# Cross-attention and quantised FFN in one kernel: a new order of each engine's work within a batch, layernorm statistics one pair ahead, and weight preparation four batches later

**Profile.** How to read it: one execution, slowest core, us unless ns; L and a number is a source line. 1 busy time by engine, 2 the same in 40 slices (tenths; PEclk the granted TensorE clock), 3 DMA queues, 4 the chain that set the end, 5 groups by cost and what they waited for, 6 DMA issues and landing times.

```text
span 213.8 us, 7515 instructions
## 1 busy us (share of the span) xinstructions
PE 180.6 (84%) x2886; PEld 119.7 (56%) x2886; DVE 174.7 (82%) x348; ACT 147.5 (69%) x311; POOL 138.2 (65%) x300
## 2 busy tenths in 40 slices
PE   4999999991999988889999899999977966684970
PEld 1357776761677655566676676777753522132760
DVE  3377898874869999999999889898733599997894
ACT  3347797792558666778777787787755999935950
POOL 7755787881777869788786887874322466520882
PEclk9999999999569999999999999999999999998576
DMA  5456566865316542443644444321000000000265
GB/s 147 85 136 113 90 114 104 142 107 96 72 28 101 76 100 54 104 95 71 110 81 99 100 84 67 76 54 29 5 0 3 0 0 0 0 0 3 60 185 150
DMA packets 48979, 15.71 MB, mean 73 GB/s; under 512 B 35824, under 2 KB 48944, under 8 KB 48944
## 3 DMA queue, kind: packets, MB, share of 16 engines
q1 hardware_dynamic: 48944, 15.23, 35.4%
HBM read 4.74 MB, written 2.10 MB: 32 GB/s over the span
## 4 chain that ended last, share of the span: by engine, by line
PE 27%; POOL 26%; DVE 19%; issue 15%; ACT 9%; DMA 1%; POOLq 0%; SPq 0%; ACTq 0%; DVEq 0%
DVE neg_max L820 6%; PE psum L627 5%; PE psum L674 5%; PE psum L618 5%; POOL v_pad L383 5%; PE psum L655 5%; PE psum L740 4%; POOL x L432 4%; ACT ctx_sb L549 4%; POOL q_parts L418 4%; POOL rstd L406 3%; POOL rstd L395 3%; DVE q_norm L848 3%; POOL k_parts L412 2%; DVE gu_round L778 2%
## 5 line engine op out<-in xcount | busy, mean ns | idle before, releaser
L820 DVE TENSOR_REDUCE neg_max<-psum 128x4 bf16<-128x512 f32 x128 | 85.1, 683 | 7.5 <-PE psum L627 7.4
L481 ACT ACTIVATE probs<-psum 128x512 f32<-128x512 f32 x128 | 72.8, 596 | 7.5 <-PE psum L632 7.3
L618 PE MATMUL psum<-ident_b,neg_max 128*128 128x128 bf16 x512 | 51.4, 224 | 6.6 <-DVE neg_max L820 5.3
L632 PE MATMUL psum<-q_stack,k_stack 32*128 32x128 f16 x512 | 51.2, 220 | 0.0
L627 PE MATMUL psum<-k_stack,q_stack 32*128 32x128 f16 x512 | 51.2, 220 | 0.0
L618 PEld LDWEIGHTS psum<-ident_b,neg_max 128*128 128x128 bf16 x512 | 32.1, 99 | 22.9 <-DVE neg_max L820 10.0
L503 ACT ACTIVATE q_parts<-q_norm 128x256 f16<-128x256 f32 x32 | 13.3, 416 | 36.9 <-DVE q_norm L848 36.8
L627 PEld LDWEIGHTS psum<-k_stack,q_stack 32*128 32x128 f16 x512 | 28.8, 94 | 14.7 <-issue 2.1
L655 PE MATMUL psum<-probs,v_pad 128*32 128x128 f32 x1024 | 36.3, 285 | 0.0
L418 POOL TENSOR_TENSOR q_parts<-q_norm,q_parts 128x256 f16<-128x256 f32 x32 | 21.6, 675 | 12.4 <-ACT q_parts L503 12.4
L655 PEld LDWEIGHTS psum<-probs,v_pad 128*32 128x32 f32 x1024 | 27.1, 113 | 3.8 <-issue 0.6
(11 more groups left out here) (85 smaller groups left out, 257.8 us busy)
## 6 DMA issues: line engine op xcount, KB each, us to landing
x_sb<-in_x_dram SPq DMA_DIRECT2D x16, 128.0 KB, 2.4
ctx_sb<-in_ctx_dram SPq DMA_DIRECT2D x16, 128.0 KB, 2.5
out_dram<-x SPq DMA_DIRECT2D x8, 256.0 KB, 2.3
k_stack<-k_parts SPq DMA_TRANSPOSE x32, 2.6
q_stack<-q_parts SPq DMA_TRANSPOSE x32, 2.5
w_dn<-in_L_ffn_w_down_dram SPq DMA_DIRECT2D x1, 176.0 KB, 4.3
w_gu<-in_L_ffn_w_gate_dram SPq DMA_DIRECT2D x1, 128.0 KB, 4.4
w_gu<-in_L_ffn_w_up_dram SPq DMA_DIRECT2D x1, 128.0 KB, 2.4
```

Of the source, the lines that this page charges most:

```text
L481: act.activation(probs[:, pb, (g + 1) % NG, :], col_scores[cb % 3], ACT.Exp, scale=SCALE).then_inc(exped, 1)
L618: pe.matmul(bank[:, t * S:(t + 1) * S], neg_max[:, gs, t:t + 1].to_broadcast([P, P]), ident_b[:, :], start=(t == 0), stop=False, skip_grou ...
L632: return pe.matmul(bank[:, t * S:(t + 1) * S], k_stack[rows_of, number(js, ps) % STACKS, t, :], q_stack[rows_of, number(js, ps) % STACKS, ...
L820: dve.tensor_reduce(neg_max[:, g, :], row_scores[(NG * b + g) % 3].rearrange("q (t k) -> q t k", t=NT), AX.X, ALU.max, negate=True).then_i ...
```

**Old kernel.**

| | before |
|---|---|
| time, median of 2 runs | 214.73 us (214.67 to 214.8) |
| profiled execution | 215.55 us, span 213.8 us |
| TensorE busy | 180.6 us (84%) |
| VectorE busy | 174.7 us (82%) |
| ScalarE busy | 147.5 us (69%) |
| GpSimd busy | 138.2 us (65%) |
| mean granted TensorE clock | 0.942 of full |

**Task.**

```python
def ref(x, ctx, clip_x, clip_down, w_gate, w_up, w_down):      # x, ctx: (32, 128, 128) f32
    # attention, 16 heads of 8; K = V = ctx
    q, k, v = layernorm(x), ctx, ctx
    attn = softmax(einsum('bhqd,bhkd->bhqk', q, k) / sqrt(8))
    x = x + einsum('bhqk,bhkd->bhqd', attn, v)
    # FFN, I = 352, with fake quantisation to 8 bits
    y = layernorm(x)
    s = sigmoid(clip_x) * max(abs(y)) / 127                    # one scale for the whole tensor
    xq = clip(round(y / s), -128, 127) * s
    h = silu(xq @ wq(w_gate).T) * (xq @ wq(w_up).T)            # wq: per row scale, rounded, clipped
    s = sigmoid(clip_down) * max(abs(h)) / 127                 # again one scale
    hq = clip(round(h / s), -128, 127) * s
    return x + hq @ wq(w_down).T
```

**Modification.**

- Weight preparation on VectorE (14 slots, one at the end of each batch) starts at batch 12 and not 8.
- The statistics of x (VectorE) and their power -1/2 (GpSimd) for a pair of batches are computed one pair ahead, into a double buffer; the first pair's come before the loop.
- VectorE: the normalised queries come after row maximum 0 and not 2; the division of the attention output comes ahead of row maximum 3.
- GpSimd: the low halves of k and q come first, then the second layernorm's variance, then the padding of V and the residual.
- ScalarE: the copy of the attention output comes ahead of exponential 0, the high half of q ahead of exponential 2; the copies of the turned weights move from step 32 to step 33, behind the last output copy.
- TensorE: the output of b-2 is turned after group 1 and not 2.

```diff
-        WEIGHTS = 8
+        WEIGHTS = 12
@@ GpSimd
+            def rstd_of(m):
+                if m < NB // 2:
+                    pool.wait_ge(stats1, m + 1)
+                    pool.tensor_scalar(ve1[:, :], bn1[:, m % 2, 2:6:3], 1.0 / D, EPS, ALU.mult,
+                                       ALU.add).then_inc(var1, 1)
+                    pool.wait_ge(var1, m + 1)
+                    wait(pool, q_normed, 2 * (m - 1))
+                    pool.tensor_tensor(rstd1[:, m % 2, :], ve1[:, :], minus_half[:, :], ALU.pow).then_inc(rstd1_done, 1)
             def step(j, p):
-                [V padding]
-                [variance of x, pow -> rstd1, waits stats1 of this pair]
+                [low half of k, low half of q, fill of h]
                 [second layernorm: ve2, rstd2, shift2]
-                [low half of k, low half of q, fill of h]
+                [V padding]
                 [x1 = x + attn]
+                if pa == 0:
+                    rstd_of(ja + 1)
+            rstd_of(0)
@@ ScalarE, step
-                exponential(0)
                 [copy of o_ps to o_sb]
+                if is_batch(j, p, NB + 1):
+                    [copies of the turned weights]
+                exponential(0)
                 [high half of k]
                 exponential(1)
-                exponential(2)
                 [high half of q]
+                exponential(2)
                 exponential(3)
                 [y]
-                if is_batch(j, p, NB):
-                    [copies of the turned weights]
@@ TensorE, step
-                    if g == 2 and exists(jo, po, NB):
+                    if g == 1 and exists(jo, po, NB):
@@ VectorE, step
+            def stats_of(m):
+                if m < NB // 2:
+                    wait_load(dve, x_in, m)
+                    wait(dve, q_normed, 2 * (m - 1))
+                    dve.bn_stats(bn1[:, m % 2, :],
+                                 x_sb[:, 2 * m:2 * m + 2, :].rearrange("t b d -> t d b")).then_inc(stats1, 1)
                 row_max(0)
-                [bn_stats of this pair, if pa == 0]
+                if pa == 0:
+                    stats_of(ja + 1)
+                [q_norm]
                 row_max(1)
                 [bn_stats of x1, largest]
                 row_max(2)
-                [q_norm]
-                row_max(3)
                 [reciprocal, attn]
+                row_max(3)
+            stats_of(0)
```

More of the change, by code:

```diff
@@ L97, in xattn_ffn_kernel @@
         ve1 = sb("ve1", [P, 2], F32)
-        rstd1 = sb("rstd1", [P, 2], F32)
+        rstd1 = sb("rstd1", [P, 2, 2], F32)
         bn2 = sb("bn2", [P, 2, 6], F32)
@@ L374, in step @@
             def step(j, p):
                 b = number(j, p)
[L377 to L386, removed]
@@ L388, in step @@
                 ja, pa = later(j, p, LEAD)
                 a = number(ja, pa)
[L390 to L408, removed]
@@ L426, in step @@
                     pool.wait_ge(h_filled, b - FILL + 1)
+                jc, pc = later(j, p, -4)
+                if p == 0 and exists(jc, pc, NB):
+                    pool.wait_ge(stats2, jc + 1)
+                    pool.tensor_scalar(ve2[:, :], bn2[:, jc % 2, 2:6:3], 1.0 / D, EPS, ALU.mult,
+                                       ALU.add).then_inc(var2, 1)
+                    pool.tensor_scalar(neg_mean2[:, :], bn2[:, jc % 2, 1:5:3], -1.0, 0.0, ALU.mult,
+                                       ALU.add).then_inc(var2, 1)
+                    pool.wait_ge(var2, 2 * jc + 2)
+                    wait(pool, y_done, 2 * jc)
+                    pool.tensor_tensor(rstd2[:, :], ve2[:, :], minus_half[:, :], ALU.pow).then_inc(rstd2_done, 1)
+                    pool.wait_ge(rstd2_done, 2 * jc + 1)
+                    pool.tensor_tensor(shift2[:, :], neg_mean2[:, :], rstd2[:, :], ALU.mult).then_inc(rstd2_done, 1)
+                if exists(j, p, NB):
+                    wait_load(pool, ctx_here, j)
+                    wait(pool, pv_done, b - 1)
+                    vp = v_pad[:, p].rearrange("k (u s) w -> k u s w", s=2)
+                    for s in range(2):
+                        pool.tensor_tensor(
+                            vp[:, :, s, s * DK:(s + 1) * DK],
+                            ctx_sb[:, b, :].rearrange("k (u s d) -> k u s d", s=2, d=DK)[:, :, s, :],
+                            ones_tile[:, 0:D // 2].rearrange("k (u d) -> k u d", d=DK), ALU.mult).then_inc(v_padded, 1)
                 jr, pr = later(j, p, -2)
@@ L490, in step @@
                     act.activation(o_sb[:, :, :].rearrange("r n q -> r (n q)"), o_ps[po], ACT.Copy).then_inc(o_copied, 1)
+                if is_batch(j, p, NB + 1):
+                    act.wait_ge(w_turned, 1)
+                    act.activation(gu_wT[:, :, :, :], w_turn[:, :, :, :], ACT.Copy).then_inc(w_ready, 1)
+                    act.wait_ge(w_turned, 3)
+                    act.activation(dn_wT[:, 0:NCH - 1, :], d_turn[:, 0:NCH - 1, :], ACT.Copy).then_inc(w_ready, 1)
+                    act.activation(dn_wT[0:CH[-1], NCH - 1, :], d_turn[0:CH[-1], NCH - 1, :], ACT.Copy).then_inc(
+                        w_ready, 1)
+                    act.activation(dn_row[:, :], d_row, ACT.Copy).then_inc(w_ready, 1)
+                exponential(0)
                 if exists(ja, pa, NB):
@@ L831, in step @@
                 row_max(0)
[L832 to L836, removed]
+                if pa == 0:
+                    stats_of(ja + 1)
+                if exists(ja, pa, NB):
+                    dve.wait_ge(rstd1_done, ja + 1)
+                    wait(dve, q_lo, a - 1)
+                    dve.tensor_scalar(q_norm[:, pa, :], x_sb[:, a, :], bn1[:, ja % 2, 3 * pa + 1:3 * pa + 2],
+                                      rstd1[:, ja % 2, pa:pa + 1],
+                                      ALU.subtract, ALU.mult).then_inc(q_normed, 1)
                 row_max(1)
```

**Outcome.** The kernel now needs 3.3% less time.

The changed kernel takes 208.04 us (median of 11 runs, 206.63 to 209.5) and the kernel before 215.31 us (10 runs beside it). The ratio is 0.9665 with a 95% interval of 0.9634 to 0.9696, so the change takes 7.2 us off (215.3 times 0.0335).

The account below looks back on a forecast made before the run. VectorE was taken to bound attention, with its work unchanged. From 214.7 us, 6.5 for the wait and slow clock, 1.0 for the orders and 0.4 for the end were subtracted, giving 207.0 us, range 203.5 to 210.3.

Parts of the forecast that it names:

- term for the removed wait: From 20 to 75 us in attention, removing the 4.4 us clip wait and the slow clock behind it gives 6.5 us.
- terms for the new orders and the end of attention: New orders give 1 us where no weights are prepared; the earlier last output copy at attention's end gives 0.4 us.
- premise that VectorE's amount of work stays as it is: VectorE, busy 24.63 of 25 us in attention, keeps its work; gains come only from idle time and stretched operations.
- the named risk: Moved transposes and divisions make TensorE and VectorE wait, 0.3 us in each of 32 batches; with a clock drop, 217 us.
- The limit named for it: At attention's end, 16 warming TensorE matmuls (3.62 us) precede the maximum's spread, so only some 0.4 of 1.7 us comes through.

**Why the prediction was right, and where it was wrong.**

The prediction gave 207.0 us, 203.5 to 210.3, faster; measured are 208.04 us and 0.9665. The total was right in part by luck: its term for the removed wait was 2.6 us too large, its terms for the new orders and the end of attention together were 1.9 us too small, and the two errors cancelled. Its premise that VectorE's amount of work stays as it is was wrong too.

**The main cause.** The change saves 7.2 us, and it is made up like this: the removed wait for the last clip value gives 3.9 us (the later start of the weight preparation alone took 0.982 of the time of before); the first layernorm's statistics one pair ahead give another 8.2 us on top of it (both together, with nothing else, took 0.9439, or 203.4 us); and the new place of the second layernorm's variance on GpSimd, behind the low halves of k and q, takes 5.0 us back (the change with that block put back ahead of them took 0.9434, or 202.9 us). The other orders come to about nothing in sum, the gain of about 1 us at the end of attention among them.

**The wait for the clips: right in kind, too large in size.** The prediction took 6.5 us for the wait of 4.4 us and the slow clock behind it. With the later start alone the kernel gained 3.9 us, and with the loads issued two batches earlier in its place 4.0 us, which shows that it is the wait. Up to batch 17 the later start gained 6.3 us, as forecast; from there to the last batch 1.8 us were lost. The weight work was now done in later batches, and 1.4 of the 1.8 us fell where the granted clock was 0.50 for 3 us; which of the two it was stays open. And the clock did not stay up, though the prediction expected it to: the changed kernel was granted 0.50, the 1.2 GHz level, from about 60 to 63 us, after 3 us in which TensorE was busy for 2.01 us. The low stretch is only shorter, 3 us for 9.

**"The change leaves VectorE's amount of work alone", and 1 us for the orders: wrong.** This is the step that failed most. VectorE was read as full (24.63 of 25 us), which was true, and its work as given, which was not. Some of its operations ran beside one of GpSimd and took up to twice as long for it. Timeline of the kernel before (start, duration, engine, line, tiles); L395 is the power of the first layernorm, L406 that of the second, and L412 the low half of k:

```profile
84.17 0.70 POOL L395 TENSOR_TENSOR rstd<-ve,minus_half 128x2 f32<-128x2 f32 x1
84.84 0.67 POOL L412 TENSOR_TENSOR k_parts<-ctx_sb,k_parts 128x256 f16<-128x256 f32 x1
84.91 0.68 DVE L848 TENSOR_SCALAR q_norm<-x_sb,bn,rstd 128x128 f32<-128x128 f32 x1
...
89.65 0.70 POOL L406 TENSOR_TENSOR rstd<-ve,minus_half 128x2 f32<-128x2 f32 x1
89.84 0.34 DVE L848 TENSOR_SCALAR q_norm<-x_sb,bn,rstd 128x128 f32<-128x128 f32 x1
...
90.58 0.67 POOL L412 TENSOR_TENSOR k_parts<-ctx_sb,k_parts 128x256 f16<-128x256 f32 x1
90.70 0.77 DVE L787 TENSOR_SCALAR gu_q<-gu_round 128x768 bf16<-128x768 int16 x1
```

And of the kernel after:

```profile
94.74 0.33 DVE L849 TENSOR_SCALAR q_norm<-x_sb,bn,rstd 128x128 f32<-128x128 f32 x1
...
95.16 0.67 POOL L390 TENSOR_TENSOR k_parts<-ctx_sb,k_parts 128x256 f16<-128x256 f32 x1 [0.67 <-ACT k_parts L508]
...
101.50 0.36 DVE L792 TENSOR_SCALAR gu_q<-gu_round 128x768 bf16<-128x768 int16 x1
```

The same q_norm takes 0.68 us when it starts beside the low half of k, and 0.33 or 0.34 us when it doesn't; gu_q 0.77 and 0.36 us. In the kernel before, between 24 and 141 us, all 13 q_norm that started just behind a low half of k took 0.68 or 0.69 us, and all 12 that ran within a power took 0.33 or 0.34 us. The Trainium skill, page "SBUF — State Buffer", section "SBUF: two separate sides", says that VectorE and GpSimd share one pair of ports: a VectorE operation that uses both of its ports, in one of the faster modes or, against a GpSimd operation that reads SBUF, with two inputs in SBUF, and a GpSimd operation exclude each other, and the one that starts first holds the pair for its whole length. Whether q_norm runs in such a mode no trace shows. The long q_norm, which ends 0.08 us behind the low half, fits the rule; the one beside the power, the same operation on the same shapes and 0.34 us within an operation of 0.70 us, shows no waiting, so the rule doesn't hold here for every GpSimd operation.

Before, the power of a pair ended and released two things at once: GpSimd's low half of k and VectorE's q_norm, which so met in every second batch. The statistics one pair ahead part them and cut the loop that ran through the power. VectorE's busy time fell by 5.2 us (174.7 to 169.5) with that one edit and the kernel's time by 8.2 us. Of the 6.2 us by which its profile ends attention earlier, 3.6 us were gained in the batches in which weights are prepared, where the prediction had left nothing to gain. How much of this is the loop and how much the shorter operations stays open, as no run had them apart. The two together don't make a fast kernel by themselves: two kernels that had both, with 168.4 and 169.4 us of VectorE, took 211.5 us and the time of before. The first had the output copy and the turn put back, the second the wait for the clips.

**The give-back: the named risk was another one.** The prediction feared that the moved transposes and divisions make TensorE and VectorE wait for each other. No such loss was found: with the output copy and the turn put back the kernel got 3.6 us slower, and with the queries and the division put back it took over 257 us. What the change lost was on GpSimd, an engine busy for 67% of the span. The chain of waits after (start, duration, what; "issue" and queue pieces between them left out) shows how it comes to matter:

```profile
64.47 0.67 POOL q_parts L396
...
65.20 0.53 POOL h L403
...
65.81 0.19 POOL ve L409
...
66.08 0.20 POOL neg_mean L411
...
66.36 0.69 POOL rstd L415
...
67.13 0.21 POOL shift L417
...
67.36 0.02 ACT y L527
...
67.76 0.36 ACT o_sb L494
```

The second variance now comes behind two low halves of 0.67 us each, and in batches 8 to 15 behind a fill of h of 0.53 us as well. ScalarE, which works in order, stands before y until shift is there (21.1 us in attention, against 0.5 us before), with the next output copy behind y, and TensorE has the turn of that output early in its own order. y itself is urgent for nobody.

The loss lies in the batches up to 17. With the variance put back, the output copy of batch 17 came 3.7 us earlier and the last one 4.1 us earlier; from batch 17 to 25 the two kernels took the same time (32.76 and 32.63 us), though in both most copies come 4.5 to 5 and 3.2 us apart in turn. So this uneven pace is not the loss. The fill of h runs in batches 8 to 15 only (45.7 to 79.9 us in the changed kernel) and lengthens the chain just there; that it is what makes the chain too long is likely and not shown, as the weight preparation starts in the same stretch and no run moved the fill alone.

**The end of attention: right in kind, too small in size.** 0.4 us was forecast and 1.0 us measured: from the end of the last V product to the first quantised input of the FFN it is 8.41 us before and 7.45 us after, and 8.42 us with only the weight copies put back (that kernel took 0.9 us more, with intervals that overlap). The limit named for it, the 3.62 us of warming matmuls, does hold the maximum up, from 154.74 to 155.34 us, but it left more of the earlier output copy to be gained than was forecast.

**What to carry to other kernels.**

When an engine is full, look at whether equal operations on it have two durations before taking its work as fixed, and see what runs beside the long ones. In a pipeline of in-order engines, place work by who stands behind its result: a small result that nobody needs soon (here the scale of y) can still hold up all that comes after its reader on the reader's engine. A change of many orders is worth taking apart even when it wins, since here one part of it with the later start gained 12.1 us and the whole 7.2 us.

**What the runs showed of the hardware.**

- A VectorE tensor_scalar of 128x128 f32 took 0.68 or 0.69 us beside a GpSimd tensor_tensor of 128x256 that started 0.06 or 0.07 us earlier (13 of 13 in the kernel before), and 0.33 or 0.34 us within a GpSimd power of 128x2 (12 of 12). The profile shows no wait for it: the operation's own duration is longer.
- The granted clock fell to 0.50 somewhere in attention in every kernel that was run, with and without the wait for the clips (60 to 63 us in the changed kernel), so a clock drop that follows one wait isn't gone with that wait. In the kernel that took over 257 us it was 0.50 from 75 to 125 us, with TensorE busy throughout:

```profile
75.00:100.00 25.00, 24.71 (x311) 16.78 (x307) 15.96 (x38) 13.32 (x31) 14.34 (x35) 0.50 0.31 65
100.00:125.00 25.00, 25.00 (x312) 17.32 (x313) 17.97 (x40) 14.16 (x31) 12.60 (x29) 0.50 0.30 60
```
